# Graph weighting in one 512 column product per block, with the two halves added by ScalarE and VectorE

**Trace summary.** One profiled execution on the slowest core, in us unless ns is written; L12 is line 12 of the kernel. 1 busy time (PEld: TensorE's weight loads), 2 busy tenths in 40 slices (PEclk: granted clock), 3 DMA queues, 4 the chain that ended last, 5 costly groups with the idle time before them and its releaser, 6 DMA issues.

```text
span 330.6 us, 6476 instructions; the slowest of 8 cores (327.8 to 330.6 us)
## 1 busy us (share of the span) xinstructions
PE 294.4 (89%) x2488; PEld 259.0 (78%) x2488; DVE 250.1 (76%) x543; ACT 202.0 (61%) x298; POOL 83.9 (25%) x93
## 2 busy tenths in 40 slices
PE   0699849478999999999999999898999999999786
PEld 0589739478999999999999998565767677688576
DVE  1887799759999999999899567767777878733572
ACT  1145688717778887787888851236667576775150
POOL 5234899910000000000000000400997000000210
PEclk9999979979999999999999999979999999999999
DMA  6969916988233443422000000007000000000000
GB/s 111 257 96 189 241 66 199 294 101 274 91 97 123 145 145 127 145 65 96 17 18 2 0 2 1 0 2 254 2 2 1 2 3 2 0 2 3 0 2 32
DMA packets 14162, 26.52 MB, mean 80 GB/s; under 512 B 3762, under 2 KB 11826, under 8 KB 12082
## 3 DMA queue, kind: packets, MB, share of 16 engines
q1 hardware_dynamic: 14132, 26.11, 29.0%
HBM read 25.85 MB, written 0.26 MB: 79 GB/s over the span
## 4 chain that ended last, share of the span: by engine, by line
PE 64%; DVE 12%; POOL 8%; issue 5%; DMA 5%; ACT 4%; SPq 0%; DVEq 0%; ACTq 0%; POOLq 0%
PE pa L521 18%; PE pt L437 10%; PE pa L625 9%; PE pq L610 6%; PE pq L457 5%; PE pq L437 5%; PE pt L568 3%; DMA att<-in_L_gnn_attn 3%; ACT edge L793 2%; DMA bkr<-in_L_gnn_bk 2%; PE pt L556 2%; PE pt L722 2%; DVE edge_mask L927 2%; PE pa L731 2%; DVE ring L1027 2%
## 5 line engine op out<-in xcount | busy, mean ns | idle before, releaser
L521 PE MATMUL pa<-proj_a,weight_a 128*128 128x256 f32 x256 | 75.7, 296 | 2.7 <-issue 1.4
L521 PE MATMUL pa<-proj_b,weight_a 128*128 128x256 f32 x256 | 73.0, 285 | 0.0
L521 PE MATMUL pa<-proj_a,weight_b 128*128 128x256 f32 x256 | 73.0, 285 | 0.0
L521 PEld LDWEIGHTS pa<-proj_a,weight_a 128*128 128x128 f32 x256 | 49.6, 194 | 3.2 <-issue 1.6
L521 PEld LDWEIGHTS pa<-proj_b,weight_a 128*128 128x128 f32 x256 | 49.8, 195 | 0.0
L521 PEld LDWEIGHTS pa<-proj_a,weight_b 128*128 128x128 f32 x256 | 49.6, 194 | 0.0
L950 DVE TENSOR_TENSOR weight_b<-pq,weight_a 128x1024 fp32r<-128x1024 f32 x32 | 39.1, 1221 | 4.4 <-ACT weight_a L785 4.4
L395 POOL TENSOR_TENSOR brstd<-own_var,minus_half 128x1 f32<-128x1 f32 x16 | 8.8, 552 | 131.5 <-DVE own_var L980 131.5
L855 ACT ACTIVATE ring<-ring,least 128x1024 f32<-128x1024 f32 x32 | 37.1, 1159 | 8.2 <-DVE least L1027 8.2
L941 DVE CUSTOM_DVE_ANT_0 edge<-s_row,edge_mask 128x2048 f32<-128x2048 f32 x16 | 38.3, 2392 | 1.1 <-ACT s_row L745 1.0
L785 ACT CAST weight_a<-pq 128x1024 fp32r<-128x1024 f32 x32 | 32.5, 1017 | 9.8 <-PE pq L437 9.5
(11 more groups left out here) (166 smaller groups left out, 526.4 us busy)
## 6 DMA issues: line engine op xcount, KB each, us to landing
adj_in<-in_adj SPq DMA_DIRECT2D x16, 1024.0 KB, 6.2
x_in_rows<-in_x SPq DMA_DIRECT2D x4, 512.0 KB, 10.5
x_tile<-in_x SPq DMA_DIRECT2D x16, 128.0 KB, 2.4
w<-in_L_gnn_W SPq DMA_DIRECT2D x2, 1024.0 KB, 7.0
w<-in_L_gnn_W SPq DMA_DIRECT2D x1, 256.0 KB, 6.1
att<-in_L_gnn_attn SPq DMA_DIRECT2D x2, 128.0 KB, 8.2
target_rows<-in_L_gnn_h_target SPq DMA_DIRECT2D x1, 256.0 KB, 9.6
wk<-in_L_gnn_Wk SPq DMA_DIRECT2D x1, 256.0 KB, 4.5
```

The source lines that it names most:

```text
L521: last = pe.matmul(pa[:, t % 2, 0:D], weights[:, h, k * P:(k + 1) * P], rows[:, j, :], start=(j == 0 and i == 0), stop=(j == NT - 1 and i ...
```

**Old kernel.**

| | before |
|---|---|
| median of 3 runs | 332.2 us (331.31 to 332.33) |
| the profiled execution's own time | 332.45 us |
| its span, slowest core | 330.6 us |
| spans of the 8 cores | 327.8 to 330.6 us |
| PE busy | 294.4 us (89%) |
| DVE busy | 250.1 us (76%) |
| ACT busy | 202.0 us (61%) |
| POOL busy | 83.9 us (25%) |

**Task.**

```python
def _L0_gnn_ref(adjacency, features, W, attn):
    h = features @ W
    s1, s2 = h @ attn[:256, 0], h @ attn[256:, 0]
    e = jax.nn.leaky_relu(s1[:, None] + s2[None, :], negative_slope=0.2)
    e = jnp.where(adjacency > 0, e, NEG_BIG)
    attention = jax.nn.softmax(e, axis=1)
    return jax.nn.elu(attention @ h)          # the graph weighting is attention @ h

h = jnp.maximum(_layernorm(x), 0.0)
x = x + _L0_gnn_ref(adj, h, W, attn)          # all 2048 rows
h = jnp.maximum(_layernorm(x), 0.0)
x = x + _L1_gnn_ref(h, ...)                   # 8 heads of attention, then a feed-forward part
```

**Change tried.** High and low rows now lie side by side in one tile, proj. For each block the high weights multiply both in one product of 512 columns, into columns 0 to 255 (high rows) and 256 to 511 (low rows) of a PSUM bank; the low weights multiply the high rows into columns 0 to 255. ScalarE copies the second half to SBUF and VectorE adds the first half to it; the elu reads the sum. On ScalarE the second half of the weights is now copied between that copy and the elu. On VectorE the edge mask and the second subtraction of the weights now stand ahead of join.

```diff
-        proj_a, proj_b = sb("proj_a", [P, NT, D], F32R, graph), sb("proj_b", [P, NT, D], F32R, graph)
+        proj = sb("proj", [P, NT, 2, D], F32R, graph)
@@ weigh(t, h), TensorE
-                        after(pe, E_bent, t - 1)
-                        after(pe, E_straight, t - 1)
+                        after(pe, E_sum, t - 1)
                     for k in range(TURNS):
                         j = h * TURNS + k
-                        products = [(weight_a, proj_a), (weight_a, proj_b), (weight_b, proj_a)]
-                        for i, (weights, rows) in enumerate(products):
-                            last = pe.matmul(pa[:, t % 2, 0:D], weights[:, h, k * P:(k + 1) * P], rows[:, j, :],
-                                             start=(j == 0 and i == 0), stop=(j == NT - 1 and i == len(products) - 1))
+                        both = (weight_a, flat(proj[:, j, :, :]), 2 * D), (weight_b, proj[:, j, 0, :], D)
+                        for i, (weights, rows, cols) in enumerate(reversed(both) if j else both):
+                            last = pe.matmul(pa[:, t % 2, 0:cols], weights[:, h, k * P:(k + 1) * P], rows, start=(j == 0 and i == 0), stop=(j == NT - 1 and i == 1))
@@ ScalarE
+            def copy_part(t):
+                if tile(t):
+                    act.wait_ge(B_av, part(t, 1))
+                    act.copy(weighed[:, t % 2, :], pa[:, t % 2, D:2 * D]).then_inc(E_half, 1)
+
             def unit_linear(t):
                 if tile(t):
-                    act.wait_ge(B_av, part(t, 1))
+                    act.wait_ge(E_sum, t + 1)
                     act.wait_ge(E_inv, t + 1)
                     after(act, E_turned, t - 1)
-                    act.activation(bent[:, t % 2, :], pa[:, t % 2, 0:D], ACT.Exp, scale=total_inv[:, t:t + 1]).then_inc(E_bent, 1)
+                    act.activation(bent[:, t % 2, :], weighed[:, t % 2, :], ACT.Exp, scale=total_inv[:, t:t + 1]).then_inc(E_bent, 1)
                     after(act, E_step, (t - 2) * POST + 2)
-                    act.activation(straight[:, t % 2, :], pa[:, t % 2, 0:D], ACT.Relu, scale=total_inv[:, t:t + 1]).then_inc(E_straight, 1)
+                    act.activation(straight[:, t % 2, :], weighed[:, t % 2, :], ACT.Relu, scale=total_inv[:, t:t + 1]).then_inc(E_straight, 1)
@@ ScalarE, step s
+                copy_part(s - 1)
+                high_weights(s, 1)
                 unit_linear(s - 1)
-                high_weights(s, 1)
                 exponentiate_scores(s + 1)
@@ VectorE
+            def add_parts(t):
+                if tile(t):
+                    dve.wait_ge(E_half, t + 1)
+                    dve.tensor_tensor(weighed[:, t % 2, :], pa[:, t % 2, 0:D], weighed[:, t % 2, :], ALU.add).then_inc(E_sum, 1)
@@ VectorE, step s
                 invert_total(s)
+                add_parts(s - 1)
+                if s > B_STEPS[0]:
+                    mask_edges(s + 3)
                 if s == NT:
                     mask_and_least(0)
+                if s != 0:
+                    low_weights(s, 1)
                 join(s - 1)
                 if s == NT:
                     mask_and_least(1, (0,))
-                low_weights(s, 1)
+                if s == 0:
+                    low_weights(s, 1)
                 if s + 1 in range(TT):
                     mask_own(s + 1)
-                if s > B_STEPS[0]:
-                    mask_edges(s + 3)
                 normalise(s - 1)
```

More of the change, by code:

```diff
@@ L119, in build @@
         contextT = sb("contextT", [SECOND + VW, 2, P])
+        weighed_only = ExitStack()
+        weighed = sb("weighed", [P, 2, D], scope=weighed_only)
+        weighed_only.close()
         context = sb("context", [P, TT, D])
@@ L194, in build @@
         B_mask, B_own, B_least, B_leaky, B_exp, B_T, B_a, B_b, B_av = sems("B_mask B_own B_least B_leaky B_exp B_T B_a B_b B_av")
-        E_inv, E_straight, E_bent, E_step, E_root, E_normed, E_turned, E_rows_a, E_rows_b, E_k, E_key, E_v, E_value = sems(
-            "E_inv E_straight E_bent E_step E_root E_normed E_turned E_rows_a E_rows_b E_k E_key E_v E_value")
+        E_inv, E_half, E_sum, E_straight, E_bent, E_step, E_root, E_normed, E_turned, E_rows_a, E_rows_b, E_k, E_key, E_v, E_value = sems(
+            "E_inv E_half E_sum E_straight E_bent E_step E_root E_normed E_turned E_rows_a E_rows_b E_k E_key E_v E_value")
         Q_stats, Q_var, Q_root, Q_normed, Q_affine, Q_turned, Q_copied, Q_proj, Q_whole = sems(
@@ L740, in high_pair @@
                 act.copy(s12[:, 2 * p:2 * p + 2, :], both[:, :, D:AUG]).then_inc(A_scores, 1)
-                act.copy(proj_a[:, 2 * p:2 * p + 2, :], both[:, :, 0:D]).then_inc(A_high, 1)
+                act.copy(proj[:, 2 * p:2 * p + 2, 0, :], both[:, :, 0:D]).then_inc(A_high, 1)
             def copy_row(g):
@@ L920, in low_pair @@
                 dve.wait_ge(A_high, p + 1)
-                dve.tensor_tensor(proj_b[:, 2 * p:2 * p + 2, :], both[:, :, 0:D], proj_a[:, 2 * p:2 * p + 2, :].bitcast(F32), ALU.subtract).then_inc(A_low, 1)
+                dve.tensor_tensor(proj[:, 2 * p:2 * p + 2, 1, :], both[:, :, 0:D], proj[:, 2 * p:2 * p + 2, 0, :].bitcast(F32), ALU.subtract).then_inc(A_low, 1)
             def mask_edges(t):
```

**Forecast.** It took VectorE with its wait (10.3 us per tile) and the loop through TensorE (10.8) as bounds, instead of 9.70; 15 periods add 9 to 17 us, the last tile 1 us: 347 us, range 338 to 353.

**Outcome.** The kernel now needs 7.3% more time.

The change makes the kernel slower by 7.3%: 356.0 and 356.5 us against 332.06 us (331.31 to 332.33), a ratio of 1.0733 with a 95% interval of 1.0700 to 1.0766.

A forecast was written before the change was run, and what follows sets the result against it.

The forecast's parts named there:

- VectorE would stand still for the root: Between last statistics and normalising, nothing is left to cover GpSimd's root: VectorE idles about 0.95 us per tile.
- a tile would take 10.3 to 10.8 us instead of 9.70: Graph stage, each tile: VectorE's work plus wait gives 10.3 us, the loop through TensorE about 10.8.
- VectorE's list with the wait (10.3): VectorE per tile: 8.93 us of present work, 0.43 for the addition, 0.95 waiting for the root; 10.3 us.
- the loop through TensorE (10.8): From half a weighting through copy, addition, mask, subtraction, join, root, normalising and turn to half a weighting: about 10.8 us.
- 15 such periods would cost 9 to 17 us: Graph stage: the longer tile time, 10.3 to 10.8 instead of 9.70 us, over 15 periods costs 9 to 17 us.
- the second term: After the last tile, copy and addition stand on the chain and cost 1 us.
- TensorE would spend about 347 ns for a block: Weighting on TensorE: 347 ns instead of 360 per block, saving 0.2 us per tile, about 3.4 us if TensorE stayed the limit.
- the sum: Whole forecast: 15 longer tile periods, 9 to 17 us, plus 1 us after the last tile.
- the forecast's rate: Extra time per steady tile period: 10.3 to 10.8 us instead of 9.70, about 0.9 us more.
- The addition priced at 0.43 us per tile: VectorE's new addition, priced by the join's first pass over 256 columns: about 0.43 us per tile.

**Why the prediction was wrong in size, and right in direction.**

The prediction was 347 us with a range of 338 to 353; the kernel took 356. The main cause of the loss is that VectorE's new order leaves GpSimd's root uncovered, so that VectorE and, behind it, TensorE wait for it in every steady tile.

- That VectorE would stand still for the root, because nothing was left between the last statistics and the normalising to cover GpSimd's work: right, and it is the main cause. The profile shows 0.93 us of idle before every steady normalising (0.95 forecast). With only that wait taken away, all else as changed, the kernel took 341.9 instead of 356.3 us: 14.4 of the 24.2 us lost, 9.7 of them between tiles 2 and 14. With VectorE's new order alone in the old kernel, and nothing added, the time was 353.0 us; with both engines' old orders back in the changed kernel, 340.7 us.
- That a tile would take 10.3 to 10.8 us instead of 9.70: right. Two tiles took 21.23 us, 10.6 each, against 19.39 before. Of its two bounds, VectorE's list with the wait (10.3) and the loop through TensorE (10.8), the loop holds by itself: tiles 12 to 14 have no edge mask left to do, VectorE has less work there, and they still took 10.55 to 10.57 us each.
- That 15 such periods would cost 9 to 17 us, and copy and addition 1 us more at the last tile: the second term was too small. From tile 2 to tile 15, 13 periods, 14.3 us were lost. From the turn of tile 14 to the normalising of tile 15 it was 2.6 us more than before, because the addition, waiting for the weighting to end, stands ahead of 2.4 us of attention masks that VectorE used to do meanwhile. With the new order alone and no addition, the last tile took 8.08 us from normalising to normalising, with it 10.67.
- That TensorE would spend about 347 ns for a block (three products before, two now) instead of 360: about right. The starts of the blocks at 141.03 and 141.38 lie 350 ns apart. The Trainium skill, "TensorE: Matmul & The Clock Gate", section "Wait — 56ns, not 53.3ns?", has products of N columns start N / 2.4 GHz plus about 2.5 ns apart at the full clock; by it a block would go from 328 to 325 ns, an estimate. The trace does not agree: 256 columns with new weights each time were 120 ns apart, 512 columns about 230 ns. Each product carries some 13 to 17 ns beyond its columns, and so leaving one out of three saved 10 ns, not 3. Alone, the wide product gave 329.65 us, 2 us under the kernel before: half of TensorE's saving went into its wait for the normalising.
- The step that failed: the sum added up equal steady tiles and had no term for the start of the stage. It said that the mask would move, and priced the move by what it uncovers late in the step, not by what it stands in front of: VectorE waited 2.40 and 3.35 us for adjacency tiles with the second subtraction and the first join behind the mask. The first normalising moved from 67.6 to 72.4 us. With the first four masks put back, it was at 65.4 to 67.9 us on every core, and the median core ended 5.5 us earlier in the profiled run.
- Also left out: the clock. TensorE's first half weighting after the longer wait took 5.11 instead of 4.39 us and the next tile's 3.80 instead of 2.87, at a granted clock of 0.51 and 0.73; that is 1.65 us. The second of these slow stretches went with the wait for the root: with that wait alone taken away no core had it, though tile 0 was as late.
- What the miss is made of: the forecast's 347 us contain 15 periods at about 0.9 us more and 1 us at the end. The 9 us that it fell short are 4.8 us up to the first tile, 3.0 us in the next two (4.8 us lost, where the forecast's rate gives 1.8; 1.65 of the 3.0 are the clock, the rest is not assigned), and about 1.5 us in tiles 2 to 15, a part of it by the addition's place in the last step. The middle of the range fitted the steady tiles; the range was too narrow for a change that also moved work at both ends of the stage.
- The addition priced at 0.43 us per tile on a nearly full VectorE: the price was right (0.42 us), its effect depends on the order. In the old order copy and addition cost 11.0 us (329.65 to 340.65). In VectorE's new order the wide product, copy, addition and ScalarE's new order together cost 3.3 us (352.97 to 356.3). That ScalarE's earlier copy of the weights made the room is argued from the waits (7.7 us of VectorE's waiting for it without the change of ScalarE's order, 0.9 us with it); no run changed that order alone. The costs of order and addition don't add up: both lie on the same loop.

**What to carry to other kernels.**

When an in-order engine hands a small result to another engine and needs the answer back, what stands between the two is not filler: count the time it covers before moving it. Here 1.09 us of latency per tile was free behind 2.3 us of independent work, and cost about 14 us once that work stood elsewhere.

A move that looks like nothing in the steady state has to be checked at the start of the pipeline too, where its input may still be on the way; an operation that waits for a transfer belongs behind all ready work, the more so when work behind it frees the buffer of the next transfer. The end needs the same look: here one short addition, put ahead of work that was ready, cost 2.6 us in the last step. And leaving out instructions of the busiest engine is worth only what the next loop leaves over.

**What the runs showed of the hardware that was not expected.**

- Products with new weights each time start 120 ns apart for 256 columns and about 230 ns for 512 at a granted clock of 1.00 (106.7 and 213.3 ns by the columns alone).
- A run of products after 5.80 us of idle TensorE ran a whole half weighting (5.11 us) at a granted clock of 0.51; with idle pieces of 1.10 and 1.47 us ahead, after a stretch at 1.00, the next one was at 0.73. Within one execution two cores had this second slow stretch (11.8 us from tile 1 to tile 2) and six did not (10.7 us). With the first slow stretch, whose length differed too, tile 0 to tile 2 took 22.6 to 25.0 us on the eight cores.
- With the first masks put back, in three of four runs one core of eight had a mean clock of 0.956 and ended 3.8 to 5.4 us after the next; in the profiled run it fell to 0.60 where attention begins, after idle pieces of 1.79 and 1.60 us. The time of the kernel is that core's.
